# Order of work on VectorE and ScalarE in stages two and three of a graph attention and expert kernel

**Trace summary.** The page is one execution under the profiler, slowest core; times in us unless marked ns, Lnnn a source line. Parts: engine busy times, 40 slices in busy tenths (PEclk is TensorE's granted clock), DMA queues, the critical chain, the costliest instruction groups (busy, mean ns, idle before and its releaser), DMA issues. The chain is left out here.

```text
span 3075.1 us, 50045 instructions
## 1 busy us (share of the span) xinstructions
PE 2872.0 (93%) x17738; PEld 2639.8 (86%) x17739; DVE 2177.5 (71%) x5871; ACT 1250.8 (41%) x2721; POOL 863.0 (28%) x1298
## 2 busy tenths in 40 slices
PE   8999997999999999999999599999999999999997
PEld 8999997899999999999999477777777777777776
DVE  6877753766666666666666577787777777778774
ACT  2332222332333333323332455555555555555552
POOL 1570173101101101011010343443443344344341
PEclk9999998999999999999999799999999999999999
DMA  5553345323333233233231544454454455445441
GB/s 182 190 151 129 127 133 182 112 95 113 113 108 114 99 121 113 94 122 114 100 113 59 161 124 113 124 147 117 116 141 129 115 132 138 113 126 146 116 101 40
DMA packets 150451, 375.10 MB, mean 122 GB/s; under 512 B 34869, under 2 KB 34885, under 8 KB 150190
## 3 DMA queue, kind: packets, MB, share of 16 engines
q1 hardware_dynamic: 87822, 246.67, 23.3%
q0 software_dynamic: 62368, 125.09, 17.2%
HBM read 268.79 MB, written 104.45 MB: 121 GB/s over the span
## 5 line engine op out<-in xcount | busy, mean ns | idle before, releaser
L1940 ACT ACTIVATE hT_hi<-banks 128x512 fp32r<-128x512 f32 x316 | 171.3, 593 | 562.5 <-PE banks L840 562.4
L1578 DVE SCALAR_TENSOR_TENSOR mixed<-banks,small_f,mixed 128x256 f32<-128x256 f32 x632 | 261.9, 477 | 128.8 <-PE banks L831 128.5
L681 PE MATMUL banks<-w_hi,hT_lo 128*128 128x344 f32 x1264 | 328.1, 320 | 0.0
L681 PE MATMUL banks<-w_lo,hT_hi 128*128 128x344 f32 x1264 | 327.0, 320 | 0.0
L681 PE MATMUL banks<-w_hi,hT_hi 128*128 128x344 f32 x1264 | 326.8, 319 | 0.0
L1924 ACT ACTIVATE T<-HG,small_f 128x256 f32<-128x256 f32 x632 | 264.7, 496 | 119.1 <-DVE small_f L1548 119.1
L1586 DVE SCALAR_TENSOR_TENSOR hT_lo<-banks,hT_hi 128x512 fp32r<-128x512 f32 x316 | 202.5, 682 | 132.3 <-ACT hT_hi L1940 132.2
L578 POOL DMA_INDIRECT HG<-table,slot_meta x158 | 158.0, 1000 | 448.1 <-DVE mixed L1570 401.7
L572 POOL DMA_INDIRECT G<-table,slot_meta x80 | 85.0, 1063 | 704.7 <-DVE GS_lo L1532 581.6
L681 PE MATMUL bank<-wfc_hi,hT_hi 128*128 128x512 f32 x632 | 263.7, 417 | 7.5 <-DVE x L1715 5.6
L681 PE MATMUL bank<-wfc_hi,hT_lo 128*128 128x512 f32 x632 | 248.8, 394 | 0.0
(11 more groups left out here) (270 smaller groups left out, 7602.4 us busy)
## 6 DMA issues: line engine op xcount, KB each, us to landing
HG<-table SPq DMA_DIRECT2D x78, 1032.0 KB, 9.0
table<-rowa SPq DMA_DIRECT2D x79, 516.0 KB, 3.0
table<-rowb SPq DMA_DIRECT2D x79, 516.0 KB, 3.4
xin<-bfc_bc POOLq DMA_DIRECT2D x79, 256.0 KB, 5.1
x<-fb_twice POOLq DMA_DIRECT2D x79, 256.0 KB, 11.5
xa<-in_x SPq DMA_DIRECT2D x39, 512.0 KB, 4.9
xin<-in_x SPq DMA_DIRECT2D x78, 256.0 KB, 3.2
out<-x SPq DMA_DIRECT2D x78, 256.0 KB, 2.1
```

Source lines behind the costliest of these rows:

```text
L681: ins = pe.matmul(o, l[:, k, :], r[:, k, a:z], start=(k == 0 and i == 0), stop=(k == last and i == 2), skip_group_check=True)
L1578: v.scalar_tensor_tensor(mixed[u][:, cols], bank[banks + h // 2][:, (h % 2) * C:(h % 2 + 1) * C], m.rden[:, u, h:h + 1], mixed[u][:, cols] ...
L1940: act.activation(hT[u][0][:, 4 * half:4 * half + 4, :].rearrange("p k n -> p (k n)"), bank[3 + half], ACT.Relu).then_inc(relu_hi, 1)
```

**Timings so far.**

| | before |
|---|---|
| median of 3 runs | 3079.87 us (3079.32 to 3081.82) |
| the profiled execution's own time | 3076.75 us |
| its span in the profile | 3075.1 us |
| mean granted TensorE clock | 0.984 |
| TensorE (PE) busy | 2872.0 us, 93% |
| VectorE (DVE) busy | 2177.5 us, 71% |
| ScalarE (ACT) busy | 1250.8 us, 41% |
| GpSimd (POOL) busy | 863.0 us, 28% |

**Task.**

```python
def gat_conv(x, src, dst, W, a_src, a_dst, bias):        # 4 heads of 256
    h = (x @ W).reshape(n, H, C)
    al_s = jnp.einsum('nhc,hc->nh', h, a_src)
    al_d = jnp.einsum('nhc,hc->nh', h, a_dst)
    e = jax.nn.leaky_relu(al_s[src] + al_d[dst], NEG_SLOPE)
    emax = jax.ops.segment_max(e, dst, num_segments=n)
    w = jnp.exp(e - emax[dst])
    denom = jax.ops.segment_sum(w, dst, num_segments=n)
    alpha = w / denom[dst]
    out = jax.ops.segment_sum(h[src] * alpha[:, :, None], dst, num_segments=n)
    return out.reshape(n, H * C) + bias
...
    # gnn: 5000 edges (the first row of edge_index as src, the second as dst) and a loop on each of 10000 nodes
    h = jax.nn.relu(gat_conv(x, src, dst, W1, a_src1, a_dst1, b1))
    h = jax.nn.relu(gat_conv(h, src, dst, W2, a_src2, a_dst2, b2))
    return h @ Wfc + bfc
...
    # ffn: 8 experts of width 64, all of them with each of the two gate shares
    probs = jax.nn.softmax(jnp.einsum('btd,de->bte', x, Wg), axis=-1)
    top_p, _top_i = jax.lax.top_k(probs, K)                # K = 2
    top_p = top_p / jnp.sum(top_p, axis=-1, keepdims=True)
    b2_sum = jnp.sum(b2, axis=0)
    for i in range(K):
        w_in = x * top_p[..., i:i + 1]
        h = jax.nn.gelu(jnp.einsum('btd,edf->ebtf', w_in, W1) + b1[:, None, None, :], approximate=False)
        out = out + jnp.einsum('ebtf,efd->btd', h, W2) + b2_sum
    return out
...
x = x + gnn(_layernorm(x))
x = x + ffn(_layernorm(x))                                 # x: 10000 x 512 float32
```

**Modification.** No operation is added, removed or resized; only the order of calls in the lists of VectorE and ScalarE changes.

- Stage two, VectorE: the eviction of a pair's second tile (`evict(s, 1)`) is done at the end of the same iteration and no longer at the start of the next. The call of `blend(n, 1)` that stood there is split: its products with the own row stay first, then come the three evictions, then the additions of the first edge (`blend_first`).
- Stage three, VectorE: `gelu_sum(p, 0)` goes ahead of `blend(n, 0)`; `gate_top(p, 1)` ahead of `mix(n, 0)`; `gate(p, 1)` ahead of `gelu_low(p, 0)`; `gelu_sum(p, 1)` ahead of `relu_low(n, 0)`; and the low GELU half of the second tile, `gelu_low`, goes from near the start of the next iteration to a place ahead of `blend(n, 1)` in this one.
- Stage three, ScalarE: `gate_tanh(p, 1)` goes ahead of `gelu_high(p, 0)`.

```diff
--- before.py
+++ after.py
@@ -1547,7 +1547,7 @@
                     v.wait_ge(norm, 4 * s.Q + 3)
                     v.tensor_tensor(m.Wn, m.W, m.rden.unsqueeze(2).to_broadcast([P, 2, 2, HEADS]), ALU.mult).then_inc(norm, 1)
 
-                def blend(s, u):
+                def blend(s, u, whole=True):
 
                     T, H, m = s.T + u, HG[s.b], small[s.b]
                     v.wait_ge(norm, 4 * s.Q + 4)
@@ -1562,12 +1562,16 @@
                         else:
                             v.scalar_tensor_tensor(mixed[u][:, cols], H[:, u, 0, cols], share, b1_bc[:, cols], ALU.mult,
                                                    ALU.add).then_inc(self_part, 1)
-                    if not s.phase:
-                        for half in range(2):
-                            cols = slice(half * 512, half * 512 + 512)
-                            v.wait_ge(self_part, 4 * T + 2 * half + 2)
-                            v.wait_ge(t0_done, 4 * T + 2 * half + 2)
-                            v.tensor_tensor(mixed[u][:, cols], mixed[u][:, cols], T0[u][:, cols], ALU.add).then_inc(blended, 2)
+                    if not s.phase and whole:
+                        blend_first(s, u)
+
+                def blend_first(s, u):
+                    T = s.T + u
+                    for half in range(2):
+                        cols = slice(half * 512, half * 512 + 512)
+                        v.wait_ge(self_part, 4 * T + 2 * half + 2)
+                        v.wait_ge(t0_done, 4 * T + 2 * half + 2)
+                        v.tensor_tensor(mixed[u][:, cols], mixed[u][:, cols], T0[u][:, cols], ALU.add).then_inc(blended, 2)
 
                 def mix(s, u, banks=3):
                     T, m = s.T + u, small[s.b]
@@ -1663,9 +1667,7 @@
                 def fast_b():
                     prepare(pair_of(0, 0))
                     for q in range(PAIRS):
-                        p, s, n, m = (pair_of(q + i, 0) for i in (-1, 0, 1, 2))
-                        if p:
-                            evict(p, 1)
+                        s, n, m = (pair_of(q + i, 0) for i in (0, 1, 2))
                         if 1 in s.us:
                             mix(s, 1)
                         if n:
@@ -1687,7 +1689,11 @@
                         if n:
                             relu_low(n, 0)
                         if n and 1 in n.us:
-                            blend(n, 1)
+                            blend(n, 1, whole=False)
+                        if 1 in s.us:
+                            evict(s, 1)
+                        if n and 1 in n.us:
+                            blend_first(n, 1)
 
                 v.wait_ge(bias_in, 16 * 5)
                 with v.If(total < 1):
@@ -1773,8 +1779,6 @@
                         two, ptwo = s and 1 in s.us, p and 1 in p.us
                         if o:
                             finish(o, 0)
-                        if o and 1 in o.us:
-                            gelu_low(o, 1)
                         if n:
                             maximum(n)
                             shifts(n)
@@ -1803,25 +1807,28 @@
                             gate(p, 0)
                         if n:
                             shares(n)
-                            blend(n, 0)
                         if p:
                             gelu_sum(p, 0)
+                        if n:
+                            blend(n, 0)
+                        if ptwo:
+                            gate_top(p, 1)
                         if n:
                             mix(n, 0)
                         if q == 0:
                             feed_weights_low()
                         if ptwo:
-                            gate_top(p, 1)
+                            gate(p, 1)
                         if p:
                             gelu_low(p, 0)
                         if ptwo:
-                            gate(p, 1)
+                            gelu_sum(p, 1)
                         if n:
                             relu_low(n, 0)
-                        if ptwo:
-                            gelu_sum(p, 1)
                         if two:
                             residual(s, 1)
+                        if ptwo:
+                            gelu_low(p, 1)
                         if n and 1 in n.us:
                             blend(n, 1)
 
@@ -2096,10 +2103,10 @@
                             gelu(p, 0)
                         if n:
                             scale_first(n, 0)
+                        if ptwo:
+                            gate_tanh(p, 1)
                         if p:
                             gelu_high(p, 0)
-                        if ptwo:
-                            gate_tanh(p, 1)
                         if n and 1 in n.us:
                             scale_first(n, 1)
                         if ptwo:
```

**Effect.** New time over old: 0.9603, so faster.

| | before | after |
|---|---|---|
| median | 3079.6 us (3075.8 to 3081.8, 4 runs) | 2956.3 us (2954.2 to 2957.8, 4 runs) |
| ratio to before, 95% interval | | 0.9603 (0.9592 to 0.9615) |
| span in the profile | 3075.1 us | 2955.8 us |
| TensorE busy / not busy within the span | 2872.0 / 203.1 us | 2834.1 / 121.7 us |
| TensorE weight loads busy | 2639.8 us | 2648.7 us |

The kernel is 123 us faster (119 us between the two profiled spans). The forecast was 82 us faster, with a range that began at 2975 us: the direction was right, the size too small by a third. The same 17738 TensorE products at the same clock have 81.4 us less idle time and 37.9 us less busy time.

What follows compares the result with a forecast made beforehand. TensorE, waiting only for VectorE, was taken to bound stages two and three. Stage two's 25 us plus stage three's 59 us gave 84 us, less a little for new waits: 2998 us, range 2975 to 3042 us.

Steps and rivals of the forecast that it cites:

- TensorE is the bound, and each wait that goes is saved once: Stages two and three: TensorE is busy nearly throughout and otherwise waits for VectorE, so each removed wait is time saved once.
- the slack that the prediction gave it: Stage two: the first-edge additions end later, but the mixing behind them waits for TensorE anyway.
- The price of a stall: Stages two and three: listed waits, 26.6 us and 100.0 us, taken as the time to save; 84 us forecast to go.
- 25 us for the row eviction: Stage two: with evictions ahead of the first-edge additions, about 25 of 26.6 us of waiting go.
- 30 for the masks: Stage three: the second tile's low GELU half, made a few us earlier, stops holding back the masks' turning; 30 us go.
- 25 for the expert sums: Stage three: the expert sums go ahead of blending and of the ReLU half; 25 us go.
- the wait for the second gate mostly stays: Stage three, before the second expert product: VectorE must still do the same list; some 40 of 44 us stay.
- its 4 us: Stage three, wait for the second gate: the part expected to go, in the sum 30 + 25 + 4 = 59 us.
- 0.45 us a pair: Stage three: the first sum fills VectorE's idle time before the blend, so its list ends 0.45 us earlier; TensorE arrives 0.35 earlier.
- The risk named: Stage three: low half's wait exceeds VectorE's 1.25 us free; at 0.7 us a pair, about 3107 us; chance of slower 0.05.

**Why the prediction had the direction and the places right, and the size wrong.**

**The main cause.** The whole gain is time in which TensorE, the bound of stages two and three, stood waiting for VectorE. 150 stalls are gone: 38 at the row eviction of stage two (VectorE copies a finished row out of the PSUM bank that TensorE needs next), and in stage three 37 ahead of the turning of the attention masks and 75 ahead of the turning of the expert sums (turning is a transpose on TensorE). Counted from the start of the product ahead of a stall to the start of the one behind it, less the usual interval, they held 33 + 36 + 49 = 118 us, and the profiled span fell by 119.3 us. With the order of stage two alone the kernel took 0.9902 of the time before, with that of stage three alone 0.9716.

**That TensorE is the bound, and each wait that goes is saved once: right.** No new wait of any size appeared; TensorE's time outside its products fell from 203.1 to 121.7 us, by 81.4 us. The prediction's sum was 84 us, so it foresaw the listed idle time well, and only that. In stage two the first-edge additions now come later, and the mixing behind them had the slack that the prediction gave it: its waits for TensorE fell from 128.5 to 81.8 us, and TensorE got no new wait for it.

**The price of a stall: wrong, and this is the step that failed.** The sum took the idle time listed before each product as the price of the wait: 25 us for the row eviction, 30 for the masks, 25 for the expert sums. Measured from start to start these are 33, 36 and 49 us. Three parts are missing from the listed waits:

- The tail, 24 us. A product is shown for 0.32 us (344 columns) or 0.39 us (512 columns), but in a full stream the next starts after 0.16 or 0.23 us. A stall is listed from the modelled end, so 0.16 us of it stand in the busy time: 0.16 x 150 = 24 us.
- A wait that no row of the products lists, 7.2 us. Behind the second expert sum the first dense product also waited for VectorE's residual addition, 0.19 us in each of 38 pairs. The short turning products were still shown as busy, so only the weight loads list it (12.8 us before, 5.8 us after). It needs no stall ahead of it: with both expert sums put back behind their neighbours the second sum's turning never waited, and the dense product behind it was 6.7 us late in all.
- A slow restart, 4.3 us. Right behind a stall at an expert sum the second turning product starts 0.16 us after the first and not 0.11 us. At the masks this is under 1 us in all, at the row eviction nothing.

With the 82.2 us listed these make 118 us. That the tail costs time by itself was tried: with 158 stalls put into stage two in which TensorE waited only for its own last product, the stage took 51.6 us more (0.33 us each), 9.0 us of it listed as idle at those products, and the busy time rose by 45.0 us with the same instructions and the same clock. With both expert sums put back the kernel took 20.7 us more in its profile, 7.6 us of it listed as waits of the products for the sums and the second gate.

The weight loads show more of it. Their records overlap each other less (3215 us of lengths in 2640 us of busy time, for the products 5732 us in 2872), and their idle time fell by 128 us, nearer to the true 119 than the 81 us of the products. The Trainium skill says in "Perfetto Trace Analysis", section "Identifying the Most-Contended Engine", that matmul busy time is no good measure of how near a kernel is to the peak, since matmuls are pipelined, and names the busy share of the weight loads as one of two better ones. The trace agrees: before the change, with 118 us of these stalls in the span, the products were busy for 93% of it and the loads for 86%.

**That the wait for the second gate mostly stays: right, and it did not even give its 4 us.** VectorE's list between the end of the first GELU and the second expert product holds the same work; the first sum filled idle time ahead of the blend. The prediction had this pull the list's end forward by 0.45 us a pair (its own difference, 0.68 - 0.25, is 0.43); from the GELU's end to the product it took 6.88 us before and 6.48 after, 0.40 us less. TensorE's arrival came forward by 0.43 us where the prediction had 0.35, again because the stall at the first sum was priced too low. The start-to-start time at this place was 1.36 us a pair before and 1.40 after.

**That the low GELU half must be early, and does no harm ahead of the last blend: right.** The risk named was that its wait in VectorE's list, now ahead of the last blend, would delay the maximum behind it and go round the loop. It waits 16.5 us over all pairs for ScalarE, and the maximum behind it, which had waited 1.3 us a pair for TensorE, has lost nearly all of that slack (50.0 to 3.2 us) without holding TensorE back. With the low half put back near the start of the next iteration the kernel took 0.9704 of the time before instead of 0.9603.

**Parts do not add up to their stalls.** The expert sums held 49 us of stalls before, but putting them back late costs only 21 to 24 us. The likely reason is that the second gate and with it the GELU and the ReLU half are early as well by then; this was not tried by itself. The stalls tell what the whole change gives, not what one move gives.

**Left open.** With the order of stage three alone, the start-to-start time at the second expert product is about 0.93 us in 19 of 38 pairs and about 1.42 us in 15; in the kernel after it is about 1.40 us in 33. In these two traces the kernel after has 9 us more of it in all; over 38 pairs the difference could be worth up to 19 us. What chooses between the two was not tried.

**What to carry to other kernels.**

Price a stall of a pipelined engine from the start of the instruction ahead of it to the start of the one behind it, less the interval that the same two have in a full stream, and add what the next instructions start late. Look at the waits of the weight loads too: they can list a wait that the products hide. Many short stalls are worth much more than their idle time: at the expert sums, waits listed with 0.34 us each went with 0.65 us lost. And where an engine in order feeds the bound, put what the bound waits for next at the front of its list, as long as the work pushed back has its own slack.

**What the runs showed of the hardware.**

- In a full stream with a new weight load for each product, 128x344 products start 0.16 us apart and 128x512 products 0.23 us apart, while they are shown 0.32 and 0.39 us long.
- A wait of TensorE for its own last product costs 0.33 us here, 0.22 us ahead of the next product and 0.10 us behind it. The busy share of TensorE's products was 96% with and without 158 of them; that of the weight loads fell from 90% to 88%.
- Of four 128x128 transposes right behind a stall at the expert sums, the second starts 0.16 us after the first; without the stall, 0.11 us.
- A weight load that waited for VectorE's residual addition started 0.05 us after that addition's end.
